# Softmax diagonal turned as one 100x8 block and spread over the partitions by DMA through DRAM

**Profile.** How to read it: one execution, slowest core, us unless ns; L and a number is a source line. 1 busy time by engine, 2 the same in 40 slices (tenths; PEclk the granted TensorE clock), 3 DMA queues, 4 the chain that set the end, 5 groups by cost and what they waited for, 6 DMA issues and landing times. The chain is left out here.

```text
span 1544.0 us, 33929 instructions
## 1 busy us (share of the span) xinstructions
PE 1420.4 (92%) x10786; PEld 1216.9 (79%) x10787; DVE 1067.2 (69%) x2485; ACT 729.0 (47%) x2193; POOL 557.6 (36%) x483
## 2 busy tenths in 40 slices
PE   6999999999975999999999999999999629999997
PEld 5899989999974888888888888888888417777775
DVE  6988998898874777777777777777777413344433
ACT  7888778878841443443443444444344202222221
POOL 2454444545545342343343244244234021122112
PEclk9999999999996999999999999999999859999999
DMA  3000100010003121011111111111100061011000
GB/s 144 12 12 23 33 24 15 26 32 11 21 22 102 50 77 50 27 55 52 40 54 52 27 49 52 49 45 53 48 26 25 9 191 58 30 31 31 29 28 14
DMA packets 39019, 66.82 MB, mean 43 GB/s; under 512 B 7785, under 2 KB 28745, under 8 KB 38442
## 3 DMA queue, kind: packets, MB, share of 16 engines
q1 hardware_dynamic: 33690, 51.39, 10.9%
q0 software_dynamic: 3968, 7.63, 1.6%
q10 hardware_dynamic: 1296, 7.01, 1.4%
HBM read 53.73 MB, written 12.78 MB: 43 GB/s over the span
## 5 line engine op out<-in xcount | busy, mean ns | idle before, releaser
L811 ACT ACTIVATE down<-b_bank 120x300 f32<-120x300 f32 (+3 forms) x384 | 194.1, 506 | 273.8 <-PE b_bank L708 269.6
L952 DVE TENSOR_REDUCE b_neg_max<-b_bank 125x1 f32<-125x361 f32 (+1 forms) x416 | 213.6, 530 | 104.8 <-PE b_bank L690 104.5
L626 POOL TENSOR_TENSOR b_q_hi<-b_qT_hi,b_block_of 96x500 fp32r<-96x500 f32 (+1 forms) x96 | 109.1, 1161 | 444.0 <-DVE b_qT_hi L894 444.0
L312 POOL TENSOR_TENSOR a_diag<-a_probs,a_ident 100x800 f32<-100x800 f32 x64 | 125.3, 1958 | 216.8 <-ACT a_probs L267 216.6
L267 ACT ACTIVATE a_probs<-a_scores,a_neg_max 100x100 f32<-100x100 f32 x512 | 185.7, 366 | 4.3 <-DVE a_share L359 4.2
L1168 PE MATMUL c_bank<-gate_up,c_x_T 128*128 x512 | 158.7, 463 | 0.6 <-ACT c_x_T L1218 0.6
L690 PE MATMUL b_bank<-b_k_hi,b_q_hi 97*125 97x362 f32 (+1 forms) x416 | 142.8, 346 | 2.9 <-DVE b_neg_max L952 1.9
L708 PE MATMUL b_bank<-b_q_hi,b_k_hi 98*120 98x300 f32 (+3 forms) x384 | 142.7, 372 | 0.3
L1168 PEld LDWEIGHTS c_bank<-gate_up,c_x_T 128*128 128x128 f32 x512 | 95.7, 192 | 49.5 <-issue 2.7
L708 PE MATMUL b_bank<-b_q_hi,b_k_lo 98*120 98x300 f32 (+3 forms) x384 | 132.4, 345 | 0.0
L708 PE MATMUL b_bank<-b_q_lo,b_k_hi 98*120 98x300 f32 (+3 forms) x384 | 132.2, 344 | 0.0
(11 more groups left out here) (185 smaller groups left out, 3478.9 us busy)
## 6 DMA issues: line engine op xcount, KB each, us to landing
down<-in_ctxT SPq DMA_DIRECT2D x32, 362.0 KB, 3.0
gate_up<-in_gate_up SPq DMA_DIRECT2D x15, 704.0 KB, 5.5
gate_up<-x SPq DMA_DIRECT2D x64, 100.0 KB
down<-in_down ACTq DMA_DIRECT2D x8, 768.0 KB, 8.8
c_x_tile<-sorted SPq DMA_DIRECT2D x32, 128.5 KB, 2.1
a_x_raw<-in_xT SPq DMA_DIRECT2D x9, 400.0 KB, 4.4
a_x_nat<-in_x SPq DMA_DIRECT2D x8, 400.0 KB
x<-a_y SPq DMA_DIRECT2D x8, 400.0 KB
```

The costliest lines, as they stand in the source:

```text
L312: pool.tensor_tensor(diag[:, c % 2].rearrange("s i b t -> s (i b) t"), probs[:, c % 2].rearrange("s i b t -> s (i b) t"), eye, ALU.mult).t ...
L626: pool.tensor_tensor(cols, raw(q[:, part, :]).unsqueeze(1).to_broadcast([PR, n, S]), block_of[:, h0:h0 + n].unsqueeze(2).to_broadcast([PR, ...
L811: act.activation(probs[0:n, j, col:col + w], exp_ps[e % 2][0:n, 0:w], ACT.Exp).then_inc(exp_done, 1)
L952: dve.tensor_reduce(neg_max[0:w, t:t + 1], stream_ps[t % 3][0:w, 0:S2], AX_X, ALU.max, negate=True).then_inc(max_done, 1)
```

**Starting point.**

| what | value |
|---|---|
| median of 3 runs | 1547.37 us (1546.99 to 1550.27) |
| span of the profiled execution | 1544.0 us |
| TensorE (PE) busy, share of the span | 92% |
| VectorE (DVE) busy, share of the span | 69% |
| from 200 to 300 us, in the first stage: PE, DVE, ScalarE (ACT), GpSimd (POOL) busy | 95.71, 91.11, 78.19, 49.54 us |
| from 300 to 400 us: the same | 95.48, 89.53, 79.87, 48.86 us |
| TensorE clock granted in both stretches | 1.00 of full speed |
| the last matmuls of the first stage | about 453 us |

**Reference program.**

```python
Q = einsum('bse,ned->nbsd', x, WQ)           # x: 32 x 100 x 256, N=16 heads, D=64
K = einsum('bse,ned->nbsd', x, WK)
scores = triu(einsum('nbsd,nbSd->nbsS', K, Q) / sqrt(64))
scores = where(scores == 0, finfo(float32).min, scores)
attn = softmax(scores, axis=-1)
inp_down = einsum('bse,ned->nbsd', x, WV_down)
v_down = einsum('nbss,nbsd->nbsd', attn, inp_down)
delta = mean(einsum('nbsd,nde->nbse', v_down, WV_up), axis=0)
x = layernorm(x + x + delta)
```

**Patch.** The shares are made as 100x8 (one number for each token, sequence and head) instead of 100x512. TensorE turns them in one transpose to 8x100, at the head of its position; ScalarE copies that to SBUF, first in its position. SyncE stores the 8x100 block to a scratch tensor in DRAM, waits for it, and loads it back in two transfers, each broadcast to 64 partitions, into `shareT`. VectorE's scaling of the values waits for those loads. SyncE's other loads and stores of the stage are issued from the same list of positions.

```diff
-        share = sb("a_share", [S, 2, GB, 2 * D1])
+        share = sb("a_share", [S, 2, 2 * GB])
+        share_rows = sb("a_share_rows", [2 * GB, 2, S])
...
+            def spread(g, c, n, u):
+
+                sp.wait_ge(rows_evac, n + 1)
+                sp.dma_start(io["shares"][c % 2], share_rows[:, c % 2, :]).then_inc(rows_out, 16)
+                sp.wait_ge(rows_out, 16 * n + 16)
+                for h in range(2):
+                    sp.dma_start(shareT[64 * h:64 * h + 64, c % 2, :].rearrange("p (b s) -> p b s", b=GB),
+                                 io["shares"][c % 2].rearrange("(b h) s -> h b s", h=2)[h].partition_broadcast(D1)).then_inc(shareT_in[c % 2], 16)
+
+            def later_load_turned(g, c, n, u):
+                if c == 0:
+                    load_turned(g + 1)
+
+            def later_load(g, c, n, u):
+                if c == 7 and not (isinstance(g, int) and g == 0):
+                    load(g)
+
+            def earlier_store(g, c, n, u):
+                if c == C1 - 1:
+                    store(g)
+
             load(0)
-            load_turned(1)
-            with sp.Fori(1, G1) as g:
-                load_turned(g + 1)
-                load(g)
-                store(g - 1)
-            store(G1 - 1)
+            run(sp, [(4, spread), (0, later_load_turned), (0, later_load), (9, earlier_store)])
...
+            def turn_shares(g, c, n, u):
+                pe.wait_ge(share_ready, n + 1)
+                wait(pe, rows_evac, n)
+                pe.transpose(share_ps[0:2 * GB, 0:S], share[:, c % 2, :], ident[0:S, 0:S]).then_inc(rows_ready, 1)
+
             def values(g, c, n, u):
-                pe.wait_ge(share_ready, n + 1)
-                wait(pe, shareT_evac, n)
-                for b in range(GB):
-                    last = pe.transpose(share_ps[:, S * b:S * b + S], share[:, c % 2, b, :], ident[0:S, 0:S])
-                last.then_inc(shareT_ready, 1)
...
-            run(pe, [(0, project_qk), (1, score), (4, values), (7, expand)])
+            run(pe, [(4, turn_shares), (0, project_qk), (1, score), (4, values), (7, expand)])
...
             def share_copy(g, c, n, u):
-                act.wait_ge(shareT_ready, n + 1)
-                wait(act, v_scaled, n - 1)
-                act.activation(shareT[:, c % 2, :], share_ps[:, 0:GS], ACT.Copy, scale=1.0 / N1).then_inc(shareT_evac, 1)
+                act.wait_ge(rows_ready, n + 1)
+                wait(act, rows_out, 16 * (n - 1))
+                act.activation(share_rows[:, c % 2, :], share_ps[0:2 * GB, 0:S], ACT.Copy, scale=1.0 / N1).then_inc(rows_evac, 1)
...
-            run(act, [(0, evacuate), (2, exps), (4, share_copy), (5, values_hi), (0, next_tokens_hi), (0, later_weights_hi)])
+            run(act, [(4, share_copy), (0, evacuate), (2, exps), (5, values_hi), (0, next_tokens_hi), (0, later_weights_hi)])
...
-                wait(dve, shareT_ready, n - 1)
+                wait(dve, rows_ready, n - 1)
                 dve.wait_ge(sums_ready, 2 * n + 2)
-                wide = lambda t: t[:, :, :].rearrange("s i b -> s (i b)").unsqueeze(2).to_broadcast([S, 2 * GB, D1])
-                dve.tensor_tensor(share[:, c % 2].rearrange("s b (h d) -> s (b h) d", h=2), wide(top), wide(inv),
-                                  ALU.mult).then_inc(share_ready, 1)
+                flat = lambda t: t[:, :, :].rearrange("s i b -> s (i b)")
+                dve.tensor_tensor(share[:, c % 2, :], flat(top), flat(inv), ALU.mult).then_inc(share_ready, 1)
 
             def scale_values(g, c, n, u):
-                dve.wait_ge(shareT_evac, n + 1)
+                dve.wait_ge(shareT_in[c % 2], 16 * (n - c % 2) + 32)
```

More of the change, by code:

```diff
@@ L125, in self_attention @@
         exp_done, diag_ready, sums_ready, share_ready = (sem(n) for n in ("a_exp_done", "a_diag_ready", "a_sums_ready", "a_share_ready"))
-        shareT_ready, shareT_evac, v_ready, v_scaled = (sem(n) for n in ("a_shareT_ready", "a_shareT_evac", "a_v_ready", "a_v_scaled"))
+        rows_ready, rows_evac, rows_out, v_ready, v_scaled = (sem(n) for n in (
+            "a_rows_ready", "a_rows_evac", "a_rows_out", "a_v_ready", "a_v_scaled"))
+        shareT_in = [sem(f"a_shareT_in{p}") for p in range(2)]
         vT_hi_made, vT_split = sem("a_vT_hi_made"), sem("a_vT_split")
@@ L1339, in decoder_layer @@
                 io[name] = nc.dram_tensor(name, (rows, cols), F32).ap()
+        if "shares" not in io:
+            io["shares"] = nc.dram_tensor("shares", (2, 2 * GB, S), F32).ap()
         if "a" in phases:
```

**After the run.** Change in run time: +5.8%.

| | before | after |
|---|---|---|
| median | 1548.7 us (1546.99 to 1550.27, 4 runs) | 1637.75 us (1634.85 to 1640.57, 4 runs) |
| span of the profiled execution | 1544.0 us | 1638.7 us |
| first and last turn of the shares start at | 32.5, 453.1 us | 32.5, 543.2 us |
| mean step from turn to turn (63 steps) | 6.68 us | 8.11 us |

The kernel became slower: the ratio is 1.0576, with a 95% interval of 1.0561 to 1.0592. The whole difference lies in the first stage, whose last turn comes 90 us later. (Its last matmul is some 8 to 9 us behind that turn, at 460.8 us before and 552.5 after; the 453 us given above for the last matmuls is the last turn.)

The account below looks back on a forecast made before the run. A loop from TensorE's head through scores and VectorE's shares was to bound the first stage: 2.35, 0.85, 4.07, 0.19 and 0.1 make 7.5 to 7.6 us, 0.7 more a position, 40 us over 60; 1588 us, range 1569 to 1612.

Parts of the forecast that it names:

- The loop through VectorE: First stage: TensorE's head, first score, VectorE's masks and shares, back to the turn; 7.5 to 7.6 us before TensorE's next position.
- The size of the loop: First stage: 7.5 to 7.6 us a position, 0.7 us more than now, 40 us over some 60 full positions.
- The 100x8 multiply: VectorE's multiply for the shares: falls from 0.89 us to as small as the reciprocal, 0.189 us.
- VectorE's stretch from the first mask to the shares: VectorE's leg of the loop: 4.07 us, read from 254.04 to 258.11 in the old trace.
- The base: First stage before the change: 6.8 us a position, from 44 scalings in 300 us.
- The clock: TensorE: 1.2 us of new idle a position could lower the granted clock; held unlikely, sets the range's upper end.
- The trip through DRAM hides: Store and two loads, 5 to 6 us, hide before the scaling; behind a 400 KB transfer a few us in all.
- The way to the other side: VectorE runs far enough ahead, the loop doesn't bind, TensorE's 6.35 us sets the pace: about 1518 us; faster 0.06.
- the 6.35 forecast from the removed work: First stage: by work alone, fewer transposes and a smaller multiply take a position to about 6.35 us.

**Why the kernel became slower, and what the prediction got right and wrong.**

**The main cause.** The change put the transpose of the shares at the head of TensorE's position, in front of the projections and scores of that position. VectorE makes the shares last in its position, after it has masked the scores of the same TensorE position. So TensorE can't begin a position before VectorE has nearly ended the last, and VectorE can't mask before TensorE is 3.2 us into it. That round takes 8.0 us in the trace, against a mean of 6.68 us a position before. With the transpose moved behind the projections the kernel took 1581.95 us instead of 1637.75; a position of 7.03 us was left, closed over ScalarE's copy of the transposed shares, which still stood ahead of the evacuations and exponentials that GpSimd's pick and the next shares need. With that copy moved behind the evacuations as well it took 1547.33 us, level with the kernel before, and with the small multiply, the single transpose and the trip through DRAM all still in it. And the old kernel with nothing but its four transposes moved to the head took 1761.71 us.

**The loop through VectorE, right; the path beside it, missed.** The prediction read the loop from the old trace and the order in the diff: 2.35 us to the first score, 0.85 to the first mask, 4.07 for VectorE up to the shares, then the multiply. The first two legs measured 2.38 and 0.87. It had no term for a second path that starts at the same turn: the projection of q, ScalarE's evacuations and exponentials, GpSimd's pick of the diagonal. The pick ends 7.94 us after the turn, and VectorE's multiply, started while it runs, ends 0.01 to 0.04 us behind it. By VectorE's legs and a multiply of 0.17 us the round would be about 7.8 us.

**The size of the loop, wrong.** This is the step that failed: the prediction forecast 7.5 to 7.6 us a position, 0.7 more than before, 40 us in all and at most 1612 us; the loss was 89. Four terms of the sum were mis-sized:
- The 100x8 multiply was put at 0.19 us, by the reciprocal of the same shape. It takes 0.43 to 0.47 us in undisturbed positions, 0.25 more, since it ends with GpSimd's pick.
- VectorE's stretch from the first mask to the shares measured 4.28, not 4.07. In the position of the old trace that was read both halves of the scores were there when it began, and the two masks took 1.05 us. In the loop it starts as soon as the first half is there and waits for the second: 1.25 us. The two terms hang together, as the pick sets the end. With the store to DRAM made twice, one position had a multiply that started 0.14 us later than in its neighbours, after a stretch of 4.07; it took 0.30 us instead of 0.44, and the position 8.02 us like theirs.
- The base was 6.8 us a position, from one stretch. Over all 63 steps from turn to turn it is 6.68. This and the two terms above make 8.0 - 6.7 = 1.3 us where 0.7 was forecast, so 63 x 1.34 = 84 us.
- The clock was held unlikely to fall. Mostly it did not: it was granted at 0.98 and 1.00 in the two stretches of 100 us from 200 to 400 us. But five of the 63 steps took 9.4 to 9.8 us. Three of them are among the stage's first four, where TensorE had idled 5.33, 3.00 and 2.99 us ahead of the turn. Another is the one from 261.99 us. Its next turn, and a window of it (stretch, us, busy time and instructions of PE, PEld, DVE, ACT and POOL, TensorE clock, DMA share, GB/s):

```profile
271.71 0.25 PE L241 MATMUL a_bank<-a_ident,a_share 100*8 100x100 f32 x1 [1.67 <-DVE a_share L378]
```

```profile
262.00:266.00 4.00, 4.00 (x13) 3.86 (x14) 2.28 (x11) 1.24 (x3) 1.82 (x2) 0.57 0.01 3
```

TensorE worked without a break for these 4 us at a granted clock of 0.57, after 1.70 us of idle time. The five steps cost about 8 us together. 84 and 8 make 92. The stage's last three steps, which are shorter, give nearly 4 us back, and the positions of 8.1 to 8.2 us in each group make most of the rest, so that the last turn comes 90 us later.

**The trip through DRAM hides, right.** In most positions the loads land some 4 to 5 us before their use. With the store made twice, the trip was 1.2 us longer and the kernel 8 us, not 75. The prediction took 2.1 us for the small store, by a load of 128 KB; from its issue to the issue of the loads that wait for it were only 1.18 us. The Trainium skill, "DMA: Bandwidth & Descriptors", section "Anatomy of one DMA — SWDGE (gpsimd) path", gives a fixed cost of about 2.0 us for one transfer of the GpSimd path; this store went over SyncE's queue and took less. In full positions VectorE waited for the loads only once a group, behind a 400 KB store on the same queue, 1.6 to 1.8 us in the changed kernel; it did so again in the stage's last three units (5.96, 1.73 and 6.04 us).

**The way to the other side, right to be held small.** It had the time at 1518 us if VectorE ran ahead far enough for the loop not to bind. Nothing in the trace gives it that lead, since its first mask waits for the scores of each position. With the loop opened by the two moves the plain positions fell to 6.13 to 6.2 us, below the 6.35 forecast from the removed work. But the other positions of a group mostly took 6.4 to 8.0 us, among them one in which VectorE waited 3.31 us for loads behind the 400 KB store, and the mean step stayed at 6.66.

**What the parts are worth.** They do not add up. The head position alone cost the old kernel 212 us. In that order the rest of the change (smaller multiply, one transpose, DMA) saves 124 us: positions fell from about 10.25 to 8.0 us, and the granted clock, 0.83 over whole stretches with the old shares, is back at 0.98 to 1.00. With the loop open the same rest is worth about 2 us.

**What to carry to other kernels.**

Before you move an instruction in the order of an in-order engine, write down what it waits for and what that waits for, back to the same engine. If the path comes back to the engine within one position, its length is a floor under the position, however much work the change removes. Follow every path back, not only that of the two engines that are nearly full: here the one over ScalarE and GpSimd, busy for 65% and 37 to 39% of the time, ended last. Size such a loop by the leg times it will have when both engines start at the first moment they can, not by those of a trace in which the data lay ready. And look at a loop's idle time for the clock: where the idle stands ahead of matmuls that are in the loop, a lower clock can feed back into it, as it did with the old kernel's four transposes at the head.

**What the runs showed of the hardware that was not expected.**

**VectorE's small multiply ends when GpSimd's pass ends.** The 100x8 multiply takes 0.17 us while GpSimd is idle, at the very start and the very end of the stage. In the 60 other positions of the changed kernel a GpSimd pass is running when it starts, 59 times the pick of the diagonal and once the pass that makes the low half of the values, and it always ends 0.01 to 0.04 us after that pass. In one round the pick runs from 259.95 for 1.88 us, to 261.83, and the multiply from 261.42 for 0.43, to 261.85. With only TensorE's transpose moved behind the projections, it is longer still:

```profile
289.88 1.91 POOL L331 TENSOR_TENSOR a_diag<-a_probs,a_ident 100x800 f32<-100x800 f32 x1 [4.37 <-ACT a_probs L286]
290.33 1.48 DVE L378 TENSOR_TENSOR a_share<-a_top,a_inv 100x8 f32<-100x8 f32 x1
```

The multiply of eight numbers a partition lasts 1.48 us, to 291.81, and the pick ends at 291.79. The reciprocal of the same shape, with one input, has a mean of 192 ns in the changed kernel. With ScalarE's copy moved too, the multiply starts in six positions in the middle of the stage while GpSimd stands between two passes, and takes 0.17 us in each:

```profile
289.22 1.06 POOL L337 TENSOR_TENSOR a_vT_lo<-a_vT,a_vT_hi 128x400 fp32r<-128x400 f32 x1
...
290.66 0.17 DVE L378 TENSOR_TENSOR a_share<-a_top,a_inv 100x8 f32<-100x8 f32 x1
```

The Trainium skill, "SBUF — State Buffer", section "Who interferes with whom", says that a VectorE instruction with two SBUF inputs contends with a GpSimd instruction that reads SBUF, that one with at most one does not outside some modes, and that the shared pair is an exclusive lock. The trace agrees. So on a loop, a small two-input operation costs the rest of GpSimd's pass, not its own length. No run here moved or removed the pick by itself, so this stays a reading of the traces.

**TensorE's clock did not follow the idle time ahead of the turn alone.** In the changed kernel TensorE idled 1.6 to 1.7 us ahead of most turns, and the granted clock was 0.98 and 1.00 over 100 us stretches; yet after one such wait, of 1.70 us, it was 0.57 for 4 us, and after one of 2.84 us near the start of the stage it was 1.00 for the next 8 us. With the old kernel's four transposes at the head it idled mostly 2.1 to 2.2 us, the granted clock was 0.83 over whole stretches, and a position took some 1.5 us longer than the 8.79 us of the one that ran at full clock.
